# Attention written into the page loop, with gathers through small rings

**Profiler page.** The page is one execution under the profiler, slowest core; times in us unless marked ns, Lnnn a source line. Parts: engine busy times, 40 slices in busy tenths (PEclk is TensorE's granted clock), DMA queues, the critical chain, the costliest instruction groups (busy, mean ns, idle before and its releaser), DMA issues. The chain is left out here.

```text
span 656.8 us, 11389 instructions
## 1 busy us (share of the span) xinstructions
PE 564.7 (86%) x2997; PEld 369.6 (56%) x2997; DVE 429.5 (65%) x1300; ACT 296.8 (45%) x790; POOL 345.0 (53%) x430
## 2 busy tenths in 40 slices
PE   5699999999999999988999954377877888886997
PEld 3367777777777775534445422244544555555776
DVE  5477777767767651816676956156756777772777
ACT  1344444444444432245565441154553665664554
POOL 4565565565553330030146666575777577775660
PEclk9799999999999999999999977597997999996999
DMA  6100000000039981030001531599999999998995
GB/s 196 32 17 25 17 17 25 17 16 25 17 131 422 422 336 52 0 129 0 1 16 49 208 137 56 207 395 329 342 351 381 308 361 351 343 316 264 322 332 194
DMA packets 69192, 117.61 MB, mean 179 GB/s; under 512 B 7953, under 2 KB 58897, under 8 KB 66321
## 3 DMA queue, kind: packets, MB, share of 16 engines
q1 hardware_dynamic: 38112, 68.19, 28.4%
q0 software_dynamic: 10752, 29.37, 13.5%
q10 hardware_dynamic: 20272, 19.41, 8.7%
HBM read 54.03 MB, written 54.53 MB: 165 GB/s over the span
## 5 line engine op out<-in xcount | busy, mean ns | idle before, releaser
L516 POOL DMA_INDIRECT sorted_z<-big,sloti x96 | 95.5, 994 | 47.4 <-issue 26.8
L1066 DVE COPY w_d<-tab 128x387 f32 x144 | 72.9, 549 | 38.6 <-issue 20.1
L694 ACT ACTIVATE w_v<-ps,w_d 64x128 f32<-64x128 f32 x144 | 52.2, 362 | 60.2 <-PE ps L1351 56.9
L446 POOL TENSOR_TENSOR tab<-tab 128x256 f32<-128x256 f32 x32 | 23.3, 727 | 98.5 <-DVE tab L821 98.5
L558 POOL DMA_INDIRECT big<-sorted_o,sloti x64 | 60.5, 946 | 24.1 <-issue 15.2
L1111 PE MATMUL ps<-ident,weights 128*128 128x128 f32 x288 | 50.0, 299 | 25.8 <-DMA weights<-sorted_z 25.7
L1111 PE MATMUL ps<-ident,tab 128*128 128x128 f32 x384 | 57.0, 283 | 16.5 <-DMA tab<-big 7.5
L1340 PE MATMUL ps<-w_d,w_v 64*128 64x256 f32 x288 | 52.5, 443 | 18.4 <-ACT w_v L694 18.4
L1142 PE MATMUL ps<-tab 128*128 128x256 f32 x256 | 65.5, 379 | 0.0
L1111 PEld LDWEIGHTS ps<-ident,tab 128*128 128x128 f32 x384 | 46.0, 145 | 31.0 <-issue 13.8
L1105 PE MATMUL ps<-weights,big 128*128 128x512 f32 x128 | 62.1, 609 | 0.5 <-ACT big L596 0.5
(11 more groups left out here) (183 smaller groups left out, 1122.8 us busy)
## 6 DMA issues: line engine op xcount, KB each, us to landing
sorted_z<-tab SPq DMA_DIRECT2D x12, 1536.0 KB, 22.3
weights<-sorted_z SPq DMA_DIRECT2D x72, 256.0 KB, 4.7
sorted_o<-weights ACTq DMA_DIRECT2D x72, 256.0 KB
tab<-big SPq DMA_DIRECT2D x32, 256.0 KB
big<-ffn_b SPq DMA_DIRECT2D x1, 4096.0 KB, 14.3
out<-tab SPq DMA_DIRECT2D x32, 128.0 KB, 3.4
tab<-ffn_w SPq DMA_DIRECT2D x1, 3096.0 KB, 10.2
tab<-ffn_w2a SPq DMA_DIRECT2D x3, 1032.0 KB, 5.1
```

Source lines behind the costliest of these rows:

```text
L446: pool.tensor_tensor(w1tmp[:, 0, :], s1_a[:, k % 2, :], u1_a[:, k % 2, :], ALU.mult).then_inc(wt1_ready, 1)
L516: pool.indirect_dma_start(out=sorted_z[r], out_offset=bass.IndirectOffsetOnAxis(ap=sloti[:, t, r:r + 1], axis=0), in_=z2_all[:, t, :], in_ ...
L694: act.activation(ht_d[half, s % 4, :], ps[half, 2 + s % 2, 0:P], ACT.Relu, bias=w_d[half, 2 * (s % WS) + h, 2 * HID:2 * HID + 1]).then_inc ...
L1066: dve.tensor_copy(w_d[:, 2 * (s % WS) + h, :].rearrange("p (s m) -> p s m", s=3), tab3[:, :, bass.ds(s // TP * TSEG + leaf[2 * s + h] * SE ...
```

**Timings so far.**

| What | Value |
|---|---|
| Median time of three runs | 658.4 us |
| Profiled execution: its own time | 658.65 us |
| Profiled execution: span | 656.8 us |
| TensorE / VectorE busy | 564.7 us (86%) / 429.5 us (65%) |
| ScalarE / GpSimd busy | 296.8 us (45%) / 345.0 us (53%) |
| Mean granted TensorE clock | 0.953 of full speed |
| DMA, 440 to 500 us of the span | 350 GB/s, busy share 0.99 |
| DMA, 600 to 657 us | 279 GB/s, busy share 0.86 |
| TensorE busy, 377 to 440 us | 33.05 of 63 us |
| TensorE busy, 440 to 600 us | 125.96 of 160 us |

**Computes.**

```python
h = take(embeddings, x)                               # 32 x 128 tokens, 256 wide
h = h + retrieved(layernorm(h))                       # one AdamW step on a 2-layer memory, then its use
z = layernorm(h)
for r in "qkv":                                       # three trees of 16 leaves
    leaf = walk(z, node_w[r], node_b[r])              # depth 4
    y[r] = relu(z @ w1[r][leaf] + b1[r][leaf]) @ w2[r][leaf] + b2[r][leaf]
h = h + softmax(y_q @ y_k.T / 16) @ y_v               # one 128 x 128 block per sequence
```

**Modification.**

1. The four steps that turn ranks into places move from GpSimd to VectorE for all chunks.
2. Tree k's scatters of the first four chunks are issued right behind tree q's scatters of the same chunks; the others follow in the page loop as before.
3. A gather of chunk c no longer waits for all pages of its tree, but for the first min(2c + 10, 24) pairs of it. Its rows land in rings of eight tiles (q, k) and sixteen (v) in `tab`; `big` and the copies out of it are no longer used for q and k.
4. Attention of tile i is written into page iteration 42 + i, on TensorE, VectorE and ScalarE. Eight value products and outputs lie in iterations 66 to 74, and 24 behind the loop. From pair 38 the page loop uses one PSUM bank for each purpose where it used two. The copy of the transposed probabilities moves from VectorE to ScalarE.
5. Tree v's bias table takes the place of tree q's in `big`, one iteration group later, and outputs land in `big`.

```diff
+            def pairs_of(c):
+                return min(2 * c + 10, TP)
+            def await_pages(r, c):
+                n = r * TP + pairs_of(c)
+                for j in range(DS):
+                    pool.wait_ge(o_stored[j], 16 * ((n - j + DS - 1) // DS))
...
+                if 4 <= c < 4 + EARLY:
+                    scatter(1, c - 4)
...
+            pool.wait_ge(wd_ready, ST)
+            for t in range(R):
+                await_pair(TP + t // 2)
+                gather_q(t)
+            for t in range(K_LEAD):
+                gather_k(t)
+            for t in range(NT):
+                if t + R < NT:
+                    gather_q(t + R)
+                if t + K_LEAD < NT:
+                    gather_k(t + K_LEAD)
...
+                if t >= V_FROM:
+                    gather_v(2 * (t - V_FROM))
+                    gather_v(2 * (t - V_FROM) + 1)
...
+        E_FIRST, PV_FIRST = 42, 66
+        SOLO = E_FIRST - 4
+        PV_IN = PAIRS + 2 - PV_FIRST
+        T_END = E_FIRST + NT + 2
+        K_LEAD, V_FROM = 6, 21
+        def zt_bank(t):
+            return t % 2 if t < SOLO else 0
+        def hid_bank(s):
+            return 2 + s % 2 if s < SOLO else 2
+        def out_bank(s, h):
+            return 4 + 2 * h + s % 2 if s < SOLO else 4 + 2 * h
...
+            def attend(i):                       # ScalarE
+                if i < NT:
+                    act.wait_ge(qkt_ps, i + 1)
...
+                    act.copy(qkt_e[:, i % 2, :], ps[:, 3, :]).then_inc(qkt_ready, 1)
+                e = i - 2
...
+                    act.copy(pt_all[:, e, :], ps[:, 7, 0:P]).then_inc(pt_ready, 1)
+                e = i - 1
+                if 0 <= e < NT:
+                    act.wait_ge(nm_ready, e + 1)
...
+            def output(j):                       # VectorE
...
+                dve.reciprocal(rec_e[:, j % U, :], sum_e[:, j, :]).then_inc(rec_ready, 1)
+                dve.wait_ge(rec_ready, j + 1)
+                dve.scalar_tensor_tensor(out=o_all[2 * j // NT][:, j % (NT // 2), :], in0=ps[:, pv_bank(j), 0:D],
...
-            for t in range(PAIRS + 2):           # TensorE
+            for t in range(T_END):
...
+                if t >= E_FIRST:
+                    attend(t - E_FIRST)
+                if PV_FIRST <= t < PAIRS + 2:
+                    values(t - PV_FIRST)
+
+            for j in range(PV_IN, NT):
+                values(j)
```

More of the change, by code:

```diff
@@ L50 @@
 DS = SD // 2
+R = 8
 WS = 3
@@ L221, in tower, with ring @@
         at[0] = 0
[L222 to L225, removed]
+        qkt_e = cut(2 * D, 2, esc)
+        p_e, mx_e, nm_e, rec_e = cut(P, U, esc), cut(1, U, esc), cut(1, U, esc), cut(1, U, esc)
+        sum_e = cut(1, NT, esc)
+        assert at[0] <= TSEG
+        def ring(first):
+            return scr[:, first:first + R * D].rearrange("p (t d) -> p t d", d=D)
+        k_e, q_e = ring(0), ring(NL * SEG)
+        v_e = [ring(TSEG), ring(NL * SEG + TSEG)]
+        pt_all = z2_all[:, 0:NT // 2, :].rearrange("p t (e n) -> p (t e) n", e=2)
+        o_all = [z2_all[:, NT // 2:NT, :], b2_tab[:, NLEAF * D:2 * NLEAF * D].rearrange("p (t d) -> p t d", d=D)]
         ps = ctx.enter_context(nc.psum_tensor("ps", [P, 8, 512], F32))
@@ L290, in tower @@
         o_stored = [sem(f"o_stored{k}") for k in range(U)]
-        q_gathered, k_gathered = sem("q_gathered"), sem("k_gathered")
+        q_gathered = [sem(f"q_gathered{k}") for k in range(U)]
+        k_gathered = [sem(f"k_gathered{k}") for k in range(U)]
         v_gathered = [sem(f"v_gathered{k}") for k in range(U)]
-        qk_ready = [sem(f"qk_ready{k}") for k in range(U)]
         qkt_ps, qkt_ready, att_ps = sem("qkt_ps"), sem("qkt_ready"), sem("att_ps")
@@ L296, in tower @@
         pt_ready, pv_ps, rec_ready, out_ready = sem("pt_ready"), sem("pv_ps"), sem("rec_ready"), sem("out_ready")
-        out_stored = [sem(f"out_stored{k}") for k in range(U)]
+        out_stored = sem("out_stored")
         WLOADS = 5
@@ L311, in tower, with pv_bank, read_before @@
         LAG = 3
+        EARLY = 4
+        E_FIRST, PV_FIRST = 42, 66
[9 more added lines that the diff above has]
+            return 4 + 2 * h + s % 2 if s < SOLO else 4 + 2 * h
+        def pv_bank(j):
+            return 1 if j < PV_IN else (j - PV_IN) % 2
+        def read_before(s):
+            return s - 1 if s <= SOLO else s
         block = ctx.enter_context(nc.Block())
@@ L347, in _ @@
             sp.wait_ge(h1q_ready, DC * NCH)
[L348 to L360, removed]
+            sp.dma_start(b2_tab, ffn_b2.to_broadcast([P, 2 * NLEAF * D])).then_inc(b2_ready, 16)
             def load(i):
@@ L381, in _ @@
                     load_w2(2)
[L382 to L402, removed]
+                if i == TP + 2 * DS:
+                    sp.wait_ge(o_ready, ST)
+                    sp.dma_start(b2_tab[:, 0:NLEAF * D], ffn_b2v.to_broadcast([P, NLEAF * D])).then_inc(b2_ready, 16)
+            for e in range(NT):
+                sp.wait_ge(out_ready, e + 1)
+                sp.dma_start(out_v[:, e:e + 1, :], o_all[2 * e // NT][:, e % (NT // 2):e % (NT // 2) + 1, :]).then_inc(out_stored, 16)
+            sp.wait_ge(out_stored, 16 * NT)
         @block.gpsimd
@@ L500, in _, with scatter @@
             pool.memset(spare[:, 7:8], 0.0).then_inc(pageconst_ready, 1)
[L502 to L517, removed]
-            def await_pair(n):
-                if n > 0:
-                    pool.wait_ge(hid_ps, n)
+            def scatter(r, b):
+                for t in range(b * TC, (b + 1) * TC):
+                    pool.indirect_dma_start(out=sorted_z[r], out_offset=bass.IndirectOffsetOnAxis(ap=sloti[:, t, r:r + 1], axis=0),
+                                            in_=z2_all[:, t, :], in_offset=None).then_inc(z_scattered[r], 16)
             pool.wait_ge(z_filled, 16 * ZFILL)
             for c in range(1, NCH + 4):
-                if 4 <= c < NCH + 3:
-                    places(c - 4)
                 if c <= NCH:
@@ L534, in _ @@
                     pool.wait_ge(z2_kept, c - 3)
[L535 to L560, removed]
@@ new lines, in _, with await_pair, gather @@
+                    scatter(0, c - 4)
+                if 4 <= c < 4 + EARLY:
+                    scatter(1, c - 4)
+            def await_pair(n):
+                if n > 0:
+                    pool.wait_ge(hid_ps, n)
+            def pairs_of(c):
[4 more added lines that the diff above has]
+                    pool.wait_ge(o_stored[j], 16 * ((n - j + DS - 1) // DS))
+            def gather(r, t, dst, done):
+                if t % TC == 0:
+                    await_pages(r, t // TC)
+                if t >= U:
+                    pool.wait_ge(done[t % U], 16 * (t // U))
+                pool.indirect_dma_start(out=dst, out_offset=None, in_=sorted_o[r][0:2 * P * pairs_of(t // TC), :],
+                                        in_offset=bass.IndirectOffsetOnAxis(ap=sloti[:, t, r:r + 1], axis=0)
+                                        ).then_inc(done[t % U], 16)
@@ new lines, in gather_q, with gather_k, gather_v @@
+            def gather_q(t):
+                if t >= R:
+                    pool.wait_ge(qkt_ps, t - R + 1)
+                gather(0, t, q_e[:, t % R, :], q_gathered)
+            def gather_k(t):
+                if t >= R:
+                    pool.wait_ge(qkt_ps, t - R + 1)
+                gather(1, t, k_e[:, t % R, :], k_gathered)
+            def gather_v(t):
+                if t >= 2 * R:
+                    pool.wait_ge(pv_ps, t - 2 * R + 1)
+                gather(2, t, v_e[t // R % 2][:, t % R, :], v_gathered)
@@ new lines, in scatter_tile @@
+            def scatter_tile(r, t):
+                pool.indirect_dma_start(out=sorted_z[r], out_offset=bass.IndirectOffsetOnAxis(ap=sloti[:, t, r:r + 1], axis=0),
+                                        in_=z2_all[:, t, :], in_offset=None).then_inc(z_scattered[r], 16)
+            for t in range(EARLY * TC, NT):
+                await_pair((t - EARLY * TC) // 2)
+                scatter_tile(1, t)
+            for t in range(NT):
+                await_pair((NT - EARLY * TC + t) // 2)
+                scatter_tile(2, t)
@@ new lines, in _ @@
+            pool.wait_ge(wd_ready, ST)
[4 more added lines that the diff above has]
+                gather_k(t)
+            for t in range(NT):
+                if t + R < NT:
+                    gather_q(t + R)
+                if t + K_LEAD < NT:
+                    gather_k(t + K_LEAD)
+                if t == V_FROM:
+                    pool.wait_ge(wd_ready, 2 * ST)
+                if t >= V_FROM:
+                    gather_v(2 * (t - V_FROM))
+                    gather_v(2 * (t - V_FROM) + 1)
@@ L563, in _ @@
+            for t in range(2 * (NT - V_FROM), NT):
+                gather_v(t)
         @block.scalar
@@ L679, in store @@
                               o_d[:, 2 * j:2 * j + 2, :]).then_inc(o_stored[j], 16)
-            for t in range(PAIRS + LAG):
+            def attend(i):
+                if i < NT:
```

(228 more changed lines are left out.)

72 lines of the change are left out of this document (19 added, 53 removed).

**Outcome.** Faster: a run takes 1.3% less time than it did.

The kernel after takes 650.3 us (median of ten runs, 649.1 to 653.2) against 658.4 us before (656.6 to 662.6, ten runs). The ratio is 0.9874, with a 95% interval of 0.9851 to 0.9897: faster by 8.1 us, 1.3%. The profiled execution has a span of 648.7 us at a mean granted TensorE clock of 0.945; before, it was 656.8 us at 0.953.

A forecast was written before the change was run, and what follows sets the result against it. The prediction took TensorE's 2.87 us per merged iteration as floor, estimating 3.2 us, or 3.7 with outputs. From pair 42 near 520 us, 108 us of loop, 18 of outputs and 3 of store gave span near 649, time 650 us, range 636 to 662.

The forecast's parts named there:

- the stops for copied tiles: Attention stage: TensorE stops for slow reloads of q and k inside SBUF, 5.09 us in one; the change removes these reloads.
- the gap between the stages: Between page loop and attention, which ran one after the other: the change removes this gap; no separate size given.
- the matmuls would stay: Merged loop: no matmuls are removed, so an iteration needs at least 1.88 + 0.99 = 2.87 us of TensorE.
- much would be given back: Merged loop: most of what the merge saves returns as longer iterations, leaving 650 us.
- pair 42: Page loop, where attention begins: starts near 520 us, was near 526, as first pages come some 4 us earlier.
- the sum: Whole kernel: 520 us, then 108 us to 628, 18 us to 646, 3 us more; span near 649, time 650.
- the shared loop: Iterations holding pages and attention: 24 x 3.2 + 8 x 3.7 + 2 = 108 us, ending at 628 us.
- the tail: Behind the merged loop: 24 remaining outputs on VectorE, about 0.75 us each, 18 us, to 646 us.
- The start of the page loop: End of routing: places no longer hold up GpSimd's scatters, so first pages come some 4 us earlier.
- the surcharge for hand-offs: Merged iteration: nearly full ScalarE and VectorE, single banks and hand-offs lift 2.87 us to an estimated 3.2 us.
- The last store: Kernel end, behind the final output: adds 3 us, from 646 us to a span near 649 us.
- The other side: Merged loop: single banks serialise engines, iteration 3.6 us, some 12 us more, end near 662 us; chance of slower 0.18.

**Why the prediction was right.**

The forecast was 650 us and the time is 650.3 us. It had rightly that the stops for copied tiles and the gap between the stages would go, that the matmuls would stay, and that much would be given back. That the number came out to 0.3 us is luck: pair 42 came 6 us later than in the sum, the shared loop took 10.5 us less, the tail 3.5 us more, and these errors cancelled.

**Main cause.** The kernel is 8 us faster because TensorE, which sets the pace from pair 42 of the page loop on, waits less there. Between pair 42 and the end it is busy for 110 us in both kernels; its idle time fell from 20.6 us to 12.9 us. Before, 17.2 us of waits stood ahead of 640 us: 7.9 us in the page loop (0.26 us per pair for the relu), 6.4 us around the gap between page loop and attention, and 2.9 us of stops for tiles of q and k that were copied from one part of SBUF to another. The merged loop has 2.9 us. At the end 3.4 us of idle time became 10.0 us, in a tail of its own.

Most of the gain didn't need the merge. The old kernel with attention reading q and k where the gathers put them (and TensorE's loop written out) took 652.6 us (ratio 0.9894 against 0.9874 for the whole change). Its idle time behind pair 42 was 15.7 us, and it had no stop between 600 and 640 us. Against that kernel, merging removed the relu's wait and the rest of the gap, and gave nearly all of it back in the tail. The two gains can't be added: both kernels have no copies.

**The start of the page loop.** The forecast had it 4 us earlier, because GpSimd would no longer compute places between scatters, and put pair 42 near 520 us where 526 less 4 is 522. It began 0.6 us later (421.9 against 421.3 us), and pair 42 came at its old time. The step that failed is that GpSimd would have less to do there: the change also gives it 16 early scatters of tree k, which the sum put at nothing. With only these moved back into the page loop, the loop began at 418.9 us, 2.3 us earlier than before, and the last chunk's first scatter went out at 409.8 us; in the kernel after it went out at 412.8 us, and before at 411.9 us. The slots of that chunk in VectorE's timeline, before and after:

```profile
410.37 0.17 DVE L922 CAST sloti<-tab 128x12 int32<-128x12 f32 x1
```

```profile
412.36 0.17 DVE L962 CAST sloti<-tab 128x12 int32<-128x12 f32 x1
```

The Trainium skill, GPSIMD Engine Reference, section "Key points", says that VectorE is about twice as fast at elementwise work; here the four steps that make the places took 1.54 us on VectorE and 2.55 us on GpSimd, a factor of 1.7. Moving the places back alone wasn't tried, so how much of the 2.3 us is theirs isn't shown. The earlier start didn't reach the end clear of noise either: that kernel took 649.0 us (ratio 0.9829, interval 0.9780 to 0.9878), and its lead was gone before attention began.

**The shared iteration.** The forecast named 2.87 us as TensorE's floor, took 3.2 us as an estimate because ScalarE, VectorE and the single banks would be nearly full, and 3.7 us with an output. Measured are 2.89 us and 3.23 us: TensorE was busy for 94.5 of 97.4 us. The rows gave the floor exactly, and the surcharge for hand-offs was wrong. ScalarE waits up to 1.4 us for the maximum from VectorE in an iteration, but nothing that TensorE needs in its next steps hangs on that. The loop took 97.5 us (526.1 to 623.5 us) instead of 108; this is the largest error of the sum. With it falls the sentence that most of the saving is given back as longer iterations.

**The tail.** The forecast had 24 outputs at 0.75 us, VectorE's pace. Measured: 21.5 us. Here the saving is given back. Two limits lie nearly on top of each other: TensorE and VectorE hand two PSUM banks to and fro, 0.77 us a tile, and GpSimd issues a gather each 1.25 us, nearly without a pause, from 590 us to 640.6 us. Value products going round four banks left the tail at 21.9 us; eight gathers of v left out made it 18.9 us; both made it 16.3 us, and the time 644.3 us. The forecast had the first limit (0.75 us a tile) and missed the second. The last store took 3.6 us, forecast 3.

**The other side.** A time of 662 us was to come from banks that serialise the engines. Nothing of the kind showed. The real danger was the small rings: attention from pair 50 instead of 42 took 675.8 us, for most of the tiles left behind the loop then came at the pace of four gathers, 4.9 us, with TensorE waiting 2 to 3 us for each and its granted clock at 0.68.

**What to carry to other kernels.**

Before merging two stages, count what the bound engine waits for in each and take away the cheapest wait first: here leaving out a needless copy gave 6.3 us by itself, and the whole change 8.1 us. In a merged loop, take the bound engine's own rows as the iteration's length, and add a surcharge only for a wait that you can name. When buffers shrink to rings, count the issue time of everything that now has to follow the consumer, here 1.25 us per gather; it sets how early the consumer must start and how long the tail is.

**What the runs showed of the hardware.**

TensorE's clock went down again behind short waits. In the kernel after, a wait of 2.18 us for a page load, at 434.15 us, was followed by four transposes in 1.12 us instead of 0.66 us. With attention from pair 50, after two waits of 3.04 and 2.25 us, the same four transposes that took 0.66 us took 1.09 us, and the granted clock of the stretch from 608 to 640 us was 0.68 of 2.4 GHz, so parts of it ran at 1.2 GHz:

```profile
608.00:640.00 32.00, 17.52 (x101) 14.12 (x99) 7.33 (x28) 11.56 (x38) 24.15 (x26) 0.68 0.52 154
```

The four gathers behind each of these tiles are what TensorE waited for. The DMA engines' busy share is a poor guide to such a wait: it was 1.02 from 526 to 590 us in the kernel before and no page load stopped TensorE there, and 0.52 in this stretch, where each tile was late.
